# A weight remainder moved behind the first visit's maxima, and one token turn moved to another PSUM bank

## What was changed

On VectorE, `piece_lo(3)` is no longer done ahead of the first batch. It stands inside the first visit, after the maxima, the first rests of queries and keys and the normalisation of the next tokens, and ahead of the rest of key unit 3. The value units that use it already wait for it. For the first half of the first batch alone, the tokens of the second batch are turned in the heads' bank (bank 6) in place of bank 1, without the wait for bank 1 to be emptied, and ScalarE reads them there. The first product of heads into that bank waits for that copy.

```diff
@@ scalar engine, batch()
                         if v == 1 and first and c == 0:
-                            tokens_out(0, t, TOKENS_BANK)
+                            tokens_out(0, t, HEADS_BANK)
@@ vector engine, batch()
                         if c == 0 and v == 0 and later:
                             gate_choice(b - 2, xn[1])
+                        if first and c == 0 and v == 0:
+                            piece_lo(3)
                         step_rest(3)
@@ vector engine, opening
             piece_lo(2)
-            piece_lo(3)
             eng.wait_ge(lists_ready, 4)
             batch(0, 0, first=True)
@@ tensor engine, mix_quad()
                     if isinstance(u, int) and u == 1:
                         eng.wait_ge(heads_t_ready, 1)
+                    elif isinstance(u, int) and u == 0:
+                        eng.wait_ge(xn_t_ready[0], 2)
                     elif positive(u - 1):
                         eng.wait_ge(heads_split, u - 1)
@@ tensor engine, batch()
                         t = tokens_for(b, c)
-                        if v == 1 and t is not None:
+                        if v == 1 and first and c == 0:
+
+                            turn_tokens(0, t, HEADS_BANK)
+                        elif v == 1 and t is not None:
                             eng.wait_ge(proj_used[1], later_units.all(1))
                             turn_tokens(0, t, TOKENS_BANK)
```

## The computation

```python
x = x + _L0_xattn_ref(_layernorm(x), ctx_1024, Wq, Wk, Wv, Wo, bo)   # 16 heads of 64, 375 context rows
x = x + _L0_ffn_ref(_layernorm(x), ...)        # top-1 of two experts, and a shared one
x = x + _L1_xattn_ref(_layernorm(x), ctx_1024, ctx_1024, mask_BxS_bk1)
x = x + _L1_ffn_ref(_layernorm(x), ...)        # int8 product

# in _L0_xattn_ref
q = patch_embed @ Wq
k = pixel_embed @ Wk
v = pixel_embed @ Wv
sim = jnp.einsum('bihd,bjhd->bhij', q, k) * SCALE
attn = jax.nn.softmax(sim, axis=-1)
out = jnp.einsum('bhij,bjhd->bihd', attn, v)
return out.reshape(b, n, h * dh) @ Wo + bo
```

## The kernel as it stood

| | us |
|---|---|
| median of 3 executions | 914.81 |
| lowest, highest | 913.82, 915.85 |
| profiled execution | 914.61 |
| its span | 912.6 |

### One profiled run, no edit

One profiled execution on the slowest core, in us unless ns is written; L12 is line 12 of the kernel. 1 busy time (PEld: TensorE's weight loads), 2 busy tenths in 40 slices (PEclk: granted clock), 3 DMA queues, 4 the chain that ended last, 5 costly groups with the idle time before them and its releaser, 6 DMA issues.

```text
span 912.6 us, 19767 instructions
## 1 busy us (share of the span) xinstructions
PE 896.5 (98%) x6741; PEld 791.6 (87%) x6741; DVE 595.6 (65%) x1604; ACT 538.1 (59%) x1286; POOL 262.9 (29%) x354
## 2 busy tenths in 40 slices
PE   8899999999999999999999999999999999999997
PEld 7788888998888898889888888987898999998776
DVE  7688666667666667665766666666774666438767
ACT  4665655566555655655566555566572555456875
POOL 1443343333433343442443343244000000033200
PEclk9999999999999999999999999999999999999999
DMA  9402000000000000000000000000252043345522
GB/s 280 141 3 111 1 24 18 6 17 5 22 0 22 17 5 17 5 22 17 5 17 5 17 22 5 1 6 7 104 181 87 1 136 130 110 144 172 171 69 81
DMA packets 29629, 50.24 MB, mean 55 GB/s; under 512 B 2976, under 2 KB 24240, under 8 KB 27808
## 3 DMA queue, kind: packets, MB, share of 16 engines
q1 hardware_dynamic: 28048, 45.97, 16.2%
q0 software_dynamic: 1536, 3.67, 1.3%
HBM read 41.37 MB, written 8.26 MB: 54 GB/s over the span
## 4 chain that ended last, share of the span: by engine, by line
PE 89%; DVE 6%; issue 2%; ACT 1%; DMA 0%; POOL 0%; DVEq 0%
PE bank L1921 28%; PE bank L1950 10%; PE bank L1969 9%; PE bank L2078 8%; PE bank L1935 8%; PE bank L2174 8%; PE bank L1990 5%; PE bank L1894 4%; PE bank L2279 2%; PE bank L2261 2%; PE bank L2138 1%; PE bank L1867 1%; DVE neg_max L1347 1%; PE bank L2268 1%; PE bank L1903 1%
## 5 line engine op out<-in xcount | busy, mean ns | idle before, releaser
L806 POOL TENSOR_TENSOR probs<-probs,row_rcp 112x375 f32<-112x375 f32 x256 | 209.4, 842 | 385.8 <-DVE row_rcp L1353 384.5
L932 ACT ACTIVATE probs<-bank,neg_max 112x375 f32<-112x375 f32 x256 | 144.5, 570 | 57.2 <-DVE neg_max L1347 57.1
L1950 PE MATMUL bank<-ident,probs 112*125 112x112 f32 x768 | 129.0, 277 | 1.8 <-DVE probs_t L1358 1.8
L1950 PEld LDWEIGHTS bank<-ident,probs 112*125 112x125 f32 x768 | 113.5, 187 | 18.5 <-issue 3.5
L1347 DVE TENSOR_REDUCE neg_max<-bank 112x1 f32<-112x375 f32 x256 | 123.3, 539 | 8.8 <-PE bank L1935 8.7
L1358 DVE COPY probs_t<-bank 125x336 f32<-125x336 f32 x128 | 64.8, 507 | 60.8 <-PE bank L1950 56.7
L904 ACT ACTIVATE k_parts<-bank 128x376 fp32r<-128x376 f32 x128 | 62.1, 485 | 68.5 <-PE bank L1921 68.5
L1921 PE MATMUL bank<-ctx_hi,down_hi 128*128 128x376 f32 x256 | 96.3, 376 | 2.9 <-DVE q_parts L1334 1.8
L907 ACT ACTIVATE v<-bank 125x512 f32<-125x512 f32 x96 | 57.5, 599 | 63.0 <-PE bank L1921 63.0
L1338 DVE TENSOR_TENSOR k_parts<-bank,k_parts 128x376 fp32r<-128x376 f32 x128 | 69.8, 547 | 31.0 <-ACT k_parts L904 29.7
L1969 PEld LDWEIGHTS bank<-probs_t,v 125*64 125x64 f32 x1536 | 74.0, 137 | 16.3 <-issue 16.1
(11 more groups left out here) (245 smaller groups left out, 1999.3 us busy)
## 6 DMA issues: line engine op xcount, KB each, us to landing
ctx_raw<-in_ctx_t SPq DMA_DIRECT2D x16, 375.0 KB, 3.4
stage<-in_ffn_up SPq DMA_DIRECT2D x5, 1024.0 KB, 5.8
stage<-in_ffn_down SPq DMA_DIRECT2D x5, 1024.0 KB, 6.9
ring_late<-in_ctx_t SPq DMA_DIRECT2D x10, 375.0 KB, 5.9
ring_late<-in_ctx_n SPq DMA_DIRECT2D x10, 375.0 KB
routed<-xn SPq DMA_DIRECT2D x1, 2240.0 KB, 9.8
rows_in<-routed SPq DMA_DIRECT2D x5, 448.0 KB, 6.2
answers<-y_rows SPq DMA_DIRECT2D x10, 224.0 KB, 2.6
```

What stands on the lines that cost most here:

```text
L806: eng.tensor_tensor(probs[s][:, :], probs[s][:, :], row_rcp[:, s:s + 1].broadcast_to([S, C]), ALU.mult).then_inc(probs_ready, 1)
L932: eng.activation(probs[r][:, :], SCORE_BANKS[i][0:S, 0:C], ACT.Exp, bias=neg_max[:, r:r + 1], accum_out=row_sum[:, r:r + 1]).then_inc(exp_ ...
L1950: t = eng.transpose(turn_bank(i, project)[0:CJ, j * S:(j + 1) * S], probs[QUAD * v + i][:, j * CJ:(j + 1) * CJ], ident[0:S, 0:S])
```

## Forecast, written ahead of the run

TensorE, busy 98% of the span, was taken to bound the kernel. Earlier maxima 1.1 + bank 0.7 = 1.8 us, plus 0.7 us net by the clock, made 2.5 us: 912.3 us, range 911.0 to 913.8.

## Timing with the edit

The kernel needs nearly the same time, 0.19% less.

The kernel after takes 912.87 us in the median of 15 executions (911.82 to 914.19), the kernel before 914.90 (913.20 to 915.85, 15 executions). The ratio is 0.9981, with a 95% interval of 0.9973 to 0.9988: faster by 1.1 to 2.5 us. The profiled execution took 912.14 us, its span is 910.2 us (912.6 before).

The account below looks back on a forecast made before the run.

Parts of the forecast that it names:

- Faster by over 0.2%: Whole kernel time: the outcome given chance 0.64, against 0.32 for within 0.2% and 0.04 for slower.
- earlier maxima: First visit, VectorE: without wv's second remainder ahead, score maxima, exponentials, query rest and waiting key unit start about 1.1 us earlier.
- the bank: Turn of the next tokens: in the heads' bank it need not wait for ScalarE to empty a value bank; 0.7 us.
- the clock: After the 1.85 us hole: 1.7 us of full-speed time lost; a smaller hole likelier than not keeps 2.4 GHz; net 0.7 us.
- this delay: Second visit: key rest pushed behind the 1.22 us pass; maxima, first copy of turned probabilities and TensorE wait, about 0.9 us.

## Afterwards

### Why the prediction came true in its time, and in which steps it did not

**The time.** 912.3 us was forecast within 911.0 to 913.8, and 912.87 us was measured. Faster by over 0.2% had the larger chance; the ratio of 0.9981 (0.9973 to 0.9988) lies a hair short of that bound, the ratio of the medians a hair beyond it. The sum behind the forecast was 1.1 us by earlier maxima, 0.7 us by the bank and 0.7 us by the clock. The total came out near by luck in part, as the errors of its terms cancel: 0.9 us by the bank, some 0.5 us by the move up to the third visit, about 1.0 us by the clock in the medians, and some 0.4 us lost later.

**Main cause.** Two waits of TensorE in the opening are shorter: that of a key unit for the rest of the queries, and that of the turn of tokens for its bank. TensorE is busy 98% of the span, and most of the time saved reaches the end. Measured from the first visit's scores to the third's at full clock, the kernel before needs 17.43 us (read with its 1.85 us hole filled, as its own profile has a stretch at half speed). With the turn of tokens in the heads' bank alone it is 16.55 us, with the remainder's pass moved alone 16.89, with both 15.98: 0.88 us by the bank, 0.54 us by the move, 1.45 us by both. With needless transposes in all large holes of both kernels, the same distance is 17.49 and 15.97 us, 1.52 us less, and the times are 913.26 and 912.19 us, 1.07 us less. The executions without a stretch at half speed, which are those with a mean granted clock of 0.999 or more, say the same: 913.66 us in the median for the kernel before (16 executions), 912.61 for the kernel after (11), 1.05 us less; resampling these executions puts the difference between 0.5 and 1.7 us.

**Which half of the change the time shows.** Only the bank's. With it alone the kernel took 912.72 us, as low as with both (912.87 us); its six executions without a stretch took 912.56 us in the median, against 913.86 for the nine of the kernel before beside them. With the move alone it took 914.32 us against 914.98, with an interval of 0.9985 to 1.0003. The 0.54 us of the move stand in the profiles up to the third visit; that they reach the end of the kernel is not shown.

**The bank: right, a little undersized.** The turn of the second batch's tokens no longer waits for ScalarE to empty a value bank, the hole of 0.69 us goes, and ScalarE's copy hides behind the next scores. 0.7 us was forecast. 0.88 us was measured, as the turn now also starts before the last value matmul has ended: 0.23 us from the start of that matmul (34.58) to the turn (34.81), against 1.08 us before (36.52 and 37.60).

**The move: the start right, the permanent gain too high.** The maxima start 1.04 us earlier (20.61 for 21.65) and the key unit behind the query rest 4.99 us after the first scores in place of 6.13, as forecast. But this was counted as 1.1 us of permanent gain. It fades to 0.54 us by the third visit. The pass of wv's remainder now stands ahead of the last key rest and the second visit's maxima on VectorE, TensorE catches up with it, and a hole of 0.37 us opens ahead of the second turn of probabilities. With the pass cut to a sixteenth, that hole is gone, and the turn follows the matmul before it 0.54 us sooner: that is the cost of the pass. The prediction had seen this delay, priced it at 0.9 us and set it against the clock's gain alone (1.7 less 0.9 us, which is 0.8 and was put down as 0.7). It belongs to the move, clock or no clock.

**The clock: the step that failed in its mechanism.** The prediction took the half-speed stretch behind the 1.85 us hole for a property of the kernel, which a smaller hole would remove. The stretch is real and costs 1.5 us where it falls (18.94 against 17.43 us), and the profile of the kernel after has none. But it comes and goes between executions. By the mean clock (0.998 or less is read as a stretch), 26 of 42 executions of the kernel before had one, and 16 had not. With the bank changed alone, as much idle time ahead of the same key unit, in two pieces of 0.70 and 1.11 us, left the granted clock at 1.00. With the 1.85 us hole filled and nothing else, a stretch fell at 8 to 12 us, in code that had not changed (granted clock 0.61), five of eleven executions had one, and the time stayed at 914.85 us. With the move alone, the hole was 0.70 us and again five of eleven had one. Only filling the opening's holes together made it go: none in 11 executions of the kernel before, 913.26 us, 1.7 us below its median. So the profiled pair's 2.96 us is 1.45 us of change and 1.5 us of the clock in one execution.

This fits what the Trainium skill, "TensorE: Matmul & The Clock Gate", section "What's actually happening", states: the gate's observation runs free and isn't restarted with a kernel, so the point at which the rate changes shifts from one execution to the next. The traces agree in so far as the full rate was first granted at 4.8 to 8.0 us, at another time in each profile.

**From the opening to the medians.** The medians fell by 2.03 us. Two things lie between this and the 1.45 us of the opening, in opposite directions. The first is how often the stretch comes: in 4 of the 15 executions of the kernel after (913.4 to 914.2 us), against 26 of 42 of the kernel before. Chance alone would part two such samples as far in about 3 of 100 cases, though the two were not timed side by side. So the median of before lies among the executions with a stretch, that of after among those without, which adds about 1.0 us to the 1.05 us between executions without one. The gain by the clock that was forecast is there in the medians, though not by the removal of one fixed stretch. Which part of the change makes the stretch rarer is not shown: with the turn of tokens in the heads' bank it came in 7 of 28 executions (three kernels), without it, leaving out the kernel with all its holes filled, in 36 of 64 (three kernels), of which 5 of 11 with the move alone. The bank's change acts at 35 us, behind both stretches that a profile shows, so it gives no reason for this.

In the other direction, in all three profiles that have both parts, the rest of the kernel took 0.5 to 0.9 us longer than in the kernel before (875.1 to 875.5 us against 874.6). In the profile of the kernel after, this comes mostly between 690 and 790 us, where TensorE waits for nothing and the granted clock is 1.00, but its matmuls follow each other more slowly. In the kernel after they are 0.208 us apart, nine steps between these two:

```profile
776.13 0.37 PE L2084 MATMUL bank<-xs_lo,up_hi 128*128 128x448 f32 x1
...
778.00 0.37 PE L2084 MATMUL bank<-xs_lo,up_hi 128*128 128x448 f32 x1
```

In the kernel before the same ones are 0.202 us apart:

```profile
778.49 0.36 PE L2078 MATMUL bank<-xs_lo,up_hi 128*128 128x448 f32 x1
...
780.31 0.36 PE L2078 MATMUL bank<-xs_lo,up_hi 128*128 128x448 f32 x1
```

Why is not known, and one profile of each kernel can't tell whether the change brings it. That both comparisons of whole times without a stretch give 1.05 and 1.07 us, and not 1.45, fits such a loss, but is within their uncertainty.

### What to carry to other kernels

Before a half-speed stretch in one profile is put into a sum, ask how often it comes: count the executions by their mean granted clock, compare those without a stretch with each other, compare profiles by a distance between two landmarks, and fill the idle holes of both kernels with needless transposes, which here took the spread of the kernel before from 4.0 to 1.3 us. Time each half of a change alone: here one half had all of the gain that the times show. A remainder that nobody needs yet should not stand ahead of maxima that TensorE waits for; but follow the start that was won to the next two waits on the same engine, as half of it was gone there. A scratch turn into a bank that was free anyway saved the whole wait for the busy bank here.

### What the runs showed of the hardware

- The same code had its stretch at half speed at 26 to 30 us in one profile and at 8 to 12 us in another, and none in others. The first cost 1.5 us, the second 1.6 us. The first came behind a hole of 1.85 us, the second behind holes of 0.78 and 1.04 us; in four other profiles holes of 1.03 to 1.11 us were followed by none.
- By the mean clock, 26 of 42 executions of the kernel before had a stretch, 4 of 15 of the kernel after, and none of 19 once the opening's holes were filled.
- Filling the opening's holes made the kernel before faster by 1.7 us in the median (ratio 0.9987, 0.9978 to 0.9996), with more work on TensorE.
- Executions without a stretch still differed: with the move alone, one with a mean clock of 0.999 took 915.81 us and one at 1.000 took 912.33 us.
- The rounding of wv's second half came at quite different times: at 16.99 us in the profile of before, and at 20.40 us, behind a wait of 1.77 us for its load, in that of the same kernel with its hole filled. The old order hid both: the key unit behind the query rest started 6.13 and 6.09 us after the first scores.
- Uninterrupted matmuls at a granted clock of 1.00 came 0.202 us apart in one profile and 0.208 us in another.
